# Attention with four buffers for turned heads, and the values product one step later behind that step's scores and turn

## The diff under test

The turned heads go to four buffers in place of two, so that pairs alternate between two sets; the copies of a head wait for the value product of the pair two before theirs, no longer for the one just before. The value product is due 12 steps after the first unit of its pair in place of 11, and stands in the step behind the queries, the scores and the turn. To make room, the buffer of the gated product holds half a batch, the gating and the addition to the residual are done by half batches, and at_rcw and at_rcT lie in a weight buffer that is no longer read. In the two copies out of PSUM the buffer index and the wait change in the same way.

```diff
@@ -1482,9 +1482,8 @@
     SCALE = 1.0 / float(np.sqrt(NOPE + ROPE))
     UNITS = AH * CH
-    APPLY, BROADCAST, OUTPUT = 11, 12, (6, 7, 9, 10)
+    APPLY, BROADCAST, OUTPUT = 12, 12, (6, 7, 9, 10)
     TAIL = OUTPUT[-1] + 2
-    KEYROW = 3 * 128
     with ExitStack() as ctx:
         def sb(name, shape, dt=F32):
             return ctx.enter_context(nc.sbuf_tensor(name, shape, dt))
@@ -1503,14 +1502,15 @@
         qin, kin = split("at_qin", [128, T]), [split(f"at_kin{i}", [128, T]) for i in range(2)]
         vin = sb("at_vin", [128, CH, KVR])
-        g1 = m.x[:, 0:CH, :]
+        g1 = m.x[:, 0:2, :]
         q, qsw = [sb(f"at_q{i}", [128, T]) for i in range(2)], sb("at_qsw", [128, T])
         qT = [split(f"at_qT{i}", [128, T]) for i in range(2)]
         PR = [sb(f"at_P{i}", [128, T]) for i in range(4)]
-        TURNED = (KEYROW + 128) * CH - 128
-        PT = [m.x[:, CH:, :].rearrange("p t d -> p (t d)")[:, 0:TURNED], wq.rearrange("p h x -> p (h x)")[:, 0:TURNED]]
+        left = m.x.rearrange("p t (h x) -> p (t h) x", x=128)
+        PT = [left[:, 4:17, :], left[:, 17:30, :], wq[:, 0:13, :], sb("at_PT", [128, 13, 128])]
         nm, sm, rc = (sb(f"at_{n}", [128, 2, 2, CH]) for n in ("nm", "sm", "rc"))
-        rcw, rcT = sb("at_rcw", [128, CH, 2, KVR]), sb("at_rcT", [128, T])
+        rcw = wqs[:, 0:CH, :].rearrange("p i (h r) -> p i h r", h=2)
+        rcT = wqs[:, CH:, :].rearrange("p i x -> p (i x)")
         one = sb("at_one", [128, CH])
         psS = [ctx.enter_context(nc.psum_tensor(f"at_S{i}", [128, 512], F32)) for i in range(3)]
         psT = [ctx.enter_context(nc.psum_tensor(f"at_T{i}", [128, 512], F32)) for i in range(2)]
@@ -1544,11 +1544,11 @@
         def turned_rows(t, i):
-            return t[:, 128 * i:128 * i + KEYROW * (i + 1)].rearrange("p (j x) -> p j x", x=KEYROW)[:, :, 0:128]
+            return t[:, i:4 * i + 1:3, :]
         def turned_keys(t, j):
-            return t[:, KEYROW * j + 128 * j:KEYROW * j + 128 * CH]
+            return t[:, 4 * j:3 * j + CH, :].rearrange("p i x -> p (i x)")
         @block.sync
         def _(sp):
@@ -1561,7 +1561,7 @@
             sp.wait_ge(s.at_loaded, 16 * LOADS)
             out = io.out.rearrange("b (c p) d -> b p c d", p=128)
             for b in range(B):
-                sp.wait_ge(s.at_fin, b + 1)
+                sp.wait_ge(s.at_fin, 2 * b + 2)
                 sp.dma_start(out[b], m.acc[:, b * CH:(b + 1) * CH, :]).then_inc(s.at_stored, 16)
             sp.wait_ge(s.at_stored, 16 * B)
@@ -1641,7 +1641,7 @@
                         pe.wait_ge(s.at_sg, 2 * b)
                 for j in range(CH):
                     for hh in range(2):
-                        mm = pe.matmul(psO[hh * KVR:(hh + 1) * KVR, j * 128:T], vin[:, j, :], turned_keys(PT[hh], j),
+                        mm = pe.matmul(psO[hh * KVR:(hh + 1) * KVR, j * 128:T], vin[:, j, :], turned_keys(PT[2 * (pr % 2) + hh], j),
                                        start=(j == 0), stop=(j == CH - 1))
                 mm.then_inc(s.at_pv, 1)
@@ -1684,9 +1684,6 @@
                 queries(0, 1, first=True)
             def step(b, n, made, prior, more):
-                g = due(n, APPLY, made, prior)
-                if g is not None and g % 8 == 0:
-                    values(b, g // 8, prior)
                 if made and n % CH == 0 and (more or n // CH + 2 < AH):
                     queries(b, n // CH + 2, first=not prior and n // CH + 2 < 6)
                 if made:
@@ -1694,6 +1691,9 @@
                 g = due(n, 2, made, prior)
                 if g is not None:
                     turn(b, g, prior)
+                g = due(n, APPLY, made, prior)
+                if g is not None and g % 8 == 0:
+                    values(b, g // 8, prior)
                 g = due(n, BROADCAST, made, prior)
                 if g is not None and g % 8 == 0:
                     spread(b, g // 8, more or (made and n < BROADCAST))
@@ -1732,9 +1732,9 @@
                 if g is not None and g % CH < CH - 1:
                     h, i = g // CH, g % CH
                     act.wait_ge(s.at_turned, b * UNITS + g + 1)
-                    if h >= 2 or prior:
-                        act.wait_ge(s.at_pv, b * APAIRS + h // 2)
-                    act.activation(turned_rows(PT[h % 2], i), psT[g % 2][:, 0:(i + 1) * 128].rearrange("p (j x) -> p j x", x=128), ACT.Copy)\
+                    if h >= 4 or prior:
+                        act.wait_ge(s.at_pv, b * APAIRS + h // 2 - 1)
+                    act.activation(turned_rows(PT[h % 4], i), psT[g % 2][:, 0:(i + 1) * 128].rearrange("p (j x) -> p j x", x=128), ACT.Copy)\
                         .then_inc(s.at_evA, 1)
                 if made:
                     w = (n % CH + 1) * 128
@@ -1777,14 +1777,12 @@
                 dve.wait_ge(s.at_out_ready, 2 * (b - 1) + half + 1)
-                dve.tensor_tensor(g1[:, 2 * half:2 * half + 2, :], psO[:, :].rearrange("p (c d) -> p c d", d=D),
-                                  m.moe[:, bass.ds((b - 1) * CH + 2 * half, 2), :], ALU.mult).then_inc(s.at_sg, 1)
-
-            def finish(b):
-                tiles = bass.ds((b - 1) * CH, CH)
-                dve.wait_ge(s.at_sg, 2 * b)
+                tiles = bass.ds((b - 1) * CH + 2 * half, 2)
+                dve.tensor_tensor(g1[:, :, :], psO[:, :].rearrange("p (c d) -> p c d", d=D), m.moe[:, tiles, :], ALU.mult)\
+                    .then_inc(s.at_sg, 1)
+                dve.wait_ge(s.at_sg, 2 * (b - 1) + half + 1)
                 dve.tensor_tensor(m.acc[:, tiles, :], g1[:, :, :], m.acc[:, tiles, :], ALU.add).then_inc(s.at_fin, 1)
-                dve.wait_ge(s.at_fin, b)
+                dve.wait_ge(s.at_fin, 2 * (b - 1) + half + 1)
             def begin():
                 split_part(0, qin, 0, s.at_qin)
@@ -1814,9 +1812,9 @@
                 if g is not None and g % CH == CH - 1:
                     h = g // CH
                     dve.wait_ge(s.at_turned, b * UNITS + g + 1)
-                    if h >= 2 or prior:
-                        dve.wait_ge(s.at_pv, b * APAIRS + h // 2)
-                    dve.tensor_copy(turned_rows(PT[h % 2], CH - 1), psT[g % 2][:, :].rearrange("p (j x) -> p j x", x=128))\
+                    if h >= 4 or prior:
+                        dve.wait_ge(s.at_pv, b * APAIRS + h // 2 - 1)
+                    dve.tensor_copy(turned_rows(PT[h % 4], CH - 1), psT[g % 2][:, :].rearrange("p (j x) -> p j x", x=128))\
                         .then_inc(s.at_evD, 1)
                 if made:
                     w = (n % CH + 1) * 128
@@ -1843,8 +1841,6 @@
                     dve.tensor_tensor(oT[:, pr % APAIRS, :], psO[:, :], rcT[:, :], ALU.mult).then_inc(s.at_oT, 1)
                 if prior and n == OUTPUT[0] and made:
                     values_of(b)
-                if prior and n == OUTPUT[-1] + 1:
-                    finish(b)
             rows(dve, begin, step)
```

## The program it belongs to

```python
scores = jnp.einsum('bqhd,bkhd->bhqk', q, k) * scale
causal = jnp.tril(jnp.ones((seq_len, seq_len), bool))
scores = jnp.where(causal[None, None], scores, -jnp.inf)
probs = jax.nn.softmax(scores.astype(jnp.float32), axis=-1).astype(q.dtype)
out = jnp.einsum('bhqk,bkhv->bqhv', probs, v).reshape(bs, seq_len, H * VDIM)
return out @ wo.T
...
x = x + s * g          # s: this attention; g: silu of the expert layer
```

## Where the time went without the edit

| What | Value |
|---|---|
| median of three runs | 2178.07 us |
| the profiled execution's own time | 2178.94 us |
| span of its profile | 2176.8 us |
| TensorE busy (PE) | 1938.1 us (89%) |
| VectorE busy (DVE) | 1497.7 us (69%) |
| ScalarE busy (ACT) | 1023.6 us (47%) |
| GpSimd busy (POOL) | 686.0 us (32%) |
| 1875 to 1975 us, within the attention | PE 86.91, DVE 49.92, ACT 45.92, POOL 37.39 us of 100 |

### Profiler output for the unedited kernel

How to read it: one execution, slowest core, us unless ns; L and a number is a source line. 1 busy time by engine, 2 the same in 40 slices (tenths; PEclk the granted TensorE clock), 3 DMA queues, 4 the chain that set the end, 5 groups by cost and what they waited for, 6 DMA issues and landing times. The chain is left out here.

```text
span 2176.8 us, 31568 instructions
## 1 busy us (share of the span) xinstructions
PE 1938.1 (89%) x11368; PEld 1610.3 (74%) x11368; DVE 1497.7 (69%) x2213; ACT 1023.6 (47%) x1667; POOL 686.0 (32%) x574
## 2 busy tenths in 40 slices
PE   6989998998999998998999998678897989898997
PEld 5667887887887887887887877556675666676665
DVE  5658877978978877887788793477765555545453
ACT  2445555645656555555456462111104545445353
POOL 3013333423333343333333343100002443434341
PEclk9889999999999999999999997779998999999999
DMA  4001111111011111111111012300001000000000
GB/s 144 8 25 42 32 40 44 30 50 39 25 50 45 29 40 44 30 45 40 29 49 44 25 30 80 129 0 1 0 1 34 1 1 11 2 11 1 8 3 10
DMA packets 89667, 69.33 MB, mean 32 GB/s; under 512 B 5376, under 2 KB 86432, under 8 KB 89248
## 3 DMA queue, kind: packets, MB, share of 16 engines
q1 hardware_dynamic: 89536, 67.43, 10.9%
HBM read 65.06 MB, written 2.36 MB: 31 GB/s over the span
## 5 line engine op out<-in xcount | busy, mean ns | idle before, releaser
L800 DVE SCALAR_TENSOR_TENSOR conv<-piece,w,conv 128x1022 f32<-128x1022 f32 (+2 forms) x480 | 613.6, 1278 | 62.9 <-ACT conv L715 48.7
L77 PE MATMUL piece<-xnT_hi,w_hi 128*128 128x512 f32 x768 | 326.8, 426 | 5.0 <-DVE conv L800 4.1
L79 PE MATMUL piece<-xnT_hi,w_lo 128*128 128x512 f32 x768 | 309.2, 403 | 0.0
L78 PE MATMUL piece<-xnT_lo,w_hi 128*128 128x512 f32 x768 | 308.3, 401 | 0.0
L960 POOL TENSOR_TENSOR rs<-rs,minus_half 128x8 f32<-128x8 f32 x64 | 105.1, 1642 | 587.3 <-DVE rs L876 587.3
L1824 DVE TENSOR_REDUCE at_nm<-at_S 128x1 f32<-128x128 f32 (+3 forms) x256 | 122.4, 488 | 214.9 <-PE at_S L1614 214.6
L715 ACT ACTIVATE conv<-piece,w 128x1024 f32<-128x1024 f32 x160 | 177.4, 1109 | 179.6 <-PE piece L79 179.5
L1742 ACT ACTIVATE at_P<-at_S,at_nm 128x128 f32<-128x128 f32 (+3 forms) x256 | 136.3, 532 | 179.6 <-DVE at_nm L1824 178.5
L726 ACT ACTIVATE conv<-conv 128x1024 f32<-128x1024 f32 x160 | 168.7, 1054 | 38.8 <-DVE conv L800 38.0
L77 PEld LDWEIGHTS piece<-xnT_hi,w_hi 128*128 128x128 f32 x768 | 148.7, 194 | 36.6 <-issue 6.9
L79 PEld LDWEIGHTS piece<-xnT_hi,w_lo 128*128 128x128 f32 x768 | 148.1, 193 | 36.2
(11 more groups left out here) (254 smaller groups left out, 4117.7 us busy)
## 6 DMA issues: line engine op xcount, KB each, us to landing
L<-cs_rows SPq DMA_DIRECT2D x64, 512.0 KB, 5.1
w<-in_w_pack SPq DMA_DIRECT2D x16, 778.0 KB, 4.4
conv<-in_x SPq DMA_DIRECT2D x8, 512.0 KB, 7.1
conv<-in_d_w SPq DMA_DIRECT2D x2, 1024.0 KB
wo<-in_w_out SPq DMA_DIRECT2D x8, 256.0 KB, 4.7
mi_ew<-in_expert_w SPq DMA_DIRECT2D x1, 2048.0 KB
conv<-in_woT SPq DMA_DIRECT2D x1, 2048.0 KB, 15.9
out<-acc SPq DMA_DIRECT2D x4, 512.0 KB, 3.0
```

The lines of the kernel that those rows point to most:

```text
L77: pe.matmul(out, w[0], x[0], start=first, stop=False)
L78: pe.matmul(out, w[0], x[1], start=False, stop=False)
L79: return pe.matmul(out, w[1], x[0], start=False, stop=last)
L800: dve.scalar_tensor_tensor(dst, piece[slot][:, :, 0:T - k], tap_w(u, ch, TAPS - 1 - k), dst, ALU.mult, ALU.add)\
```

## Measured

New time over old: 0.990, so faster.

The changed kernel takes 2152.2 us in the median of 11 runs, against 2175.7 us for the kernel before in the runs beside it: a ratio of 0.990, with a 95% interval of 0.9877 to 0.9923. That is 23.5 us less.

What follows compares the result with a forecast made beforehand. TensorE was taken to bound the attention: 38.7 us of gaps less about 0.45 us in 32 pairs (14 us) gives 25 us, plus about 0.6 us off the tail. Expected 2152 us, range 2140 to 2168.

Steps and rivals of the forecast that it cites:

- the regular gap of 1.2 us before the values product: TensorE before the values product: waits for VectorE's late copy; scores, turns and queries put there remove about 1.2 us a pair.
- The turn that shares its PSUM buffer with the copy: TensorE's turn of the next step: waits for VectorE's late copy until about 1815.6, some 0.3 us.
- The next turn, behind ScalarE's copy: TensorE's turn after that: needs an exponential and a ScalarE copy of 0.28 us behind it, another 0.15 us or so.
- By then all is caught up: After those two turns in a pair: the values product has no wait; no further wait was counted.
- The tail: End of the kernel: splitting the last addition takes about 0.6 us off.
- The other side: Attention: TensorE's clock falls to about 0.90 and ScalarE, held at turned reciprocals, starves turns; eats 25 us, leaves 2180 us.

## Review

### Why the prediction was right, and where its steps missed

The forecast was 2152 us and the time is 2152.2 us. The direction and its cause held; two terms of the sum did not, and what they missed was made up for by gains that the sum did not have. That the two figures agree so closely is in part luck: the forecast took 26 us off a median of three runs, 2178.07 us, and the measured gain is 23.5 us off a median of 11 runs, 2175.7 us.

**The main cause: TensorE's work was in an order that met VectorE's copy too early.** The prediction said that the regular gap of 1.2 us before the values product is the wait for VectorE's last copy of turned probabilities, and that scores and a turn would fill it. With only the product's place moved behind the scores and the turn of its step, still with two buffers, the kernel took 2157.83 us against 2173.72 us (ratio 0.9907, 0.9874 to 0.9941). With the four buffers alone and the product in its old place it took 2172.8 us (1.0007, 0.9985 to 1.003), and the gap stayed at 1.20 us. With VectorE's copy put ahead of its query products the gap went from the regular pairs without any move on TensorE (2163.17 us, 0.9943, 0.9921 to 0.9964). So the order is the main cause, and it brings 16.7 of the 25.8 us by which the attention is shorter in the traces; the buffers alone are worth nothing that can be measured. The rest comes only with both. With four buffers and the product behind the turn, but one step earlier than in the change, the kernel took 2155.78 us, 2 us less than with two buffers; the intervals do not tell these apart, and in the traces the attention is 5.8 us shorter there, at a granted clock that differs in several stretches, so that the buffers' own share stays open.

**Why the copy was late.** The kernel before shows VectorE's queue ahead of it, in the timeline:

```profile
1813.66 0.68 DVE L1759 TENSOR_TENSOR at_q<-at_Q,at_cos 128x512 f32<-128x512 f32 x1
1814.25 0.68 DVE L1764 TENSOR_TENSOR at_qsw<-at_Q,at_sin 128x512 f32<-128x512 f32 x1
```

The four blocks that the copy reads were turned from 1813.11 us on, for 0.61 us; the turn at 1814.16 us, which the prediction names next to the copy, is that of the unit behind. So the copy had its input at 1813.72 us and started at 1814.85 us, right behind these two: VectorE worked them off in their order. The Trainium skill, "TensorE: Matmul & The Clock Gate", section "Architectural detail: the array is 16× 32×32, not 1× 128×128", says that VectorE's and ScalarE's queues are strictly first in, first out; this trace agrees, with 0.68 us for each of the two query products, and the copy behind them though its input was there.

**The turn that shares its PSUM buffer with the copy: mis-sized.** The prediction had TensorE's turn in the next step, which writes into the buffer that the late copy reads, wait 0.3 us; it shows as 0.47 us. The copy ends 1.38 us after the start of TensorE's turn ahead of it (1807.36 to 1808.74), and the waiting turn starts 0.14 us later still, where the prediction had under 0.1 us; the scores ahead of it end at 1.05 us (1808.41), a little sooner than it had.

**The next turn, behind ScalarE's copy: its wait did not come.** The prediction had about 0.15 us there. ScalarE's copy runs from 1809.81 us for 0.27 us and the turn starts at 1810.18 us, 0.06 us behind the mask: TensorE was held at the turn before and comes just late enough, as the copy is done at 1810.08 us.

**"By then all is caught up": the step that failed.** The prediction counted no further wait in a pair. But in the second half of a regular pair the turn that needs VectorE's other copy waits 0.48 us (1816.40 us after), where the kernel before shows 0.17 us:

```profile
1823.85 0.41 PE L1628 MATMUL at_T<-ident,at_P 128*128 128x128 f32 x2 [0.17 <-DVE conv L1819]
```

Three operations of VectorE stand back to back there: query product, scaling of the output, copy, at 1814.38, 1814.97 and 1815.57 us. TensorE is not held before the product any more and so comes to them sooner. So 0.95 us of counted waits stay in a pair, and not 0.45 us.

**Why the sum came out all the same.** By counted waits alone, 1.37 us a pair before (1.20 and 0.17) less 0.95 us after would be 0.42 us; the pair in fact went from 13.49 to 12.84 us, 0.65 us. A counted wait begins at the modelled end of the matmul before, which would have overlapped with the next one, so it is not the time lost. From start to start a mask and the turn behind it are 0.06 us apart when nothing holds them and 0.70 us when the copy does (1808.18 to 1808.88 us): 0.64 us lost, 0.47 us counted. The same measure, from start to start, closes the account of the pair from 1815.63 to 1829.12 us before (13.49 us) against 1810.61 to 1823.47 us after (12.86 us). Where the product was and where it is now, 1.34 us are won: the last turn to the product took 1.47 us and another turn to the turned reciprocals 0.34 us, and now the last turn to the next scores takes 0.04 us and the other turn to the product 0.43 us. At the two turns behind VectorE's copies 0.61 and 0.30 us are given back (scores to turn 0.87 and 1.19 us before, 1.48 and 1.49 us after). Another 0.25 us is won in the step behind the turned reciprocals and the one after it, where turns and scores follow each other sooner (1.89 us before for what takes 1.58 us after, less 0.06 us lost just ahead). Less 0.05 us in smaller differences, that is the 0.63 us. By the prediction's sum it would have been about 0.76 us a pair (1.21 us won, 0.45 us given back). Over 32 pairs the difference is some 4 us, an estimate; it was made up for by 2.7 us of clock and by stretches at the begin of a batch, which gain more than a regular pair (1.1 us with the output product in it; 2.25 us in one where the clock differs too). The Trainium skill, "TensorE: Matmul & The Clock Gate", section "Step-by-step: what each phase is for", says that the drain of one matmul overlaps with the fill of the next and that only a lone one pays for it; this trace agrees, with 0.28 us shown for a matmul of 128 columns at 1807.36 us whose successor starts at 1807.39 us.

**The tail.** Splitting the last addition was put at 0.6 us. The addition itself went from 1.23 to 0.69 us, and the stretch from the last product to the end is 0.44 us shorter (24.88 to 24.44 us).

**The other side.** As the strongest way to the other side the prediction had TensorE's granted clock fall to 0.90 and ScalarE, held at the turned reciprocals, starve the turns. ScalarE does wait there, 54.9 us in 31 places, about what it waited for the product before (56.2 us in 30), but TensorE's turns wait for ScalarE's copies only 5.3 us in the whole stage. The granted clock is 0.959 over the run against 0.958, and most of the attention runs at 1.00 in both traces, the full 2.4 GHz, so it did not fall as TensorE lost its gaps. It was not at 0.97 to 1.00 throughout before, either: one stretch at 0.90 took 2.7 us more than the same work at 1.00, and one at 0.83 answers to one at 0.90 after. TensorE had waited 2.9 and 3.5 us where the clock fell in these two, and 3.0 us where it fell after; but behind another wait of 2.9 us, at 1774.90 us before, it stayed at 1.00, so the wait alone does not explain it. By this comparison 2.7 of the 26.4 us between the two spans are clock; the medians differ by 23.5 us.

### What to carry to other kernels

When the bounding engine waits at one instruction with the same gap every round, look at where the work that it waits for stands in the other engine's queue, and at what the bounding engine has ready behind the wait: moving three lines that call the product was worth 0.9%, the buffers alone nothing. The Trainium skill, "Perfetto Trace Analysis", section "Optimization Strategy", says that such a repeated gap can mean too few buffers; here it did not, since doubling the buffers of the turned heads left the gap at 1.20 us and the pair at 13.49 us. To size a wait on TensorE, compare the distance from start to start with the same pair of instructions unhindered, and follow the schedule on all engines for one full round, because an engine that is no longer held meets the next late result.

### What was not expected

Moving VectorE's query products one step later, with nothing moved on TensorE, took away most of the product's wait (38.7 to 7.0 us) and still gave only 0.57% (0.9943): the queries of the next head ask for their result one step later, a slack that was already used up (10.7 us in 20 places), and the split of the next batch's query input, moved along with them, holds TensorE 2.6 us in each of three batches. What the move gives without the split was not run.

The four buffers, of no use by themselves, save 2.6 us in one batch once the product stands behind the turn, by a wait of 1.0 us at its begin that is gone and by a stretch that keeps its clock at 1.00 in place of 0.94; in the batch before it they save 0.1 us. Why the clock falls where it does was not tried, and in the medians (2157.83 and 2155.78 us) the difference is within the intervals. Whether the product could stand in step 12 with two buffers was not run: by the kernel's text, ScalarE's copy of a later unit would wait for a product that stands behind the turn that needs this copy.
